# Queries and keys as two fp16 parts in 64 rows instead of three bf16 parts in 96

### What does this kernel compute?

```python
h = layernorm(x)                                  # 2048 x 256
q, k, v = split(h @ W_attn)                       # 16 x 16, 4 x 16, 4 x 64
q, k = rope(q), rope(k)
scores = einsum('bkgqd,bkld->bkgql', q, k) / 4.0
ctx = einsum('bkgql,bkle->bkgqe', softmax(scores), v)
x = x + ctx @ W_out + b_out
h = layernorm(x)
quantize = lambda w: clip(round(w / (mean(abs(w)) + 1e-8)), -1, 1)
out = x + (sigmoid(h @ quantize(w1).T) * (h @ quantize(w2).T)) @ quantize(w3).T
```

### What does the change do?

Queries and keys become two fp16 parts (a ScalarE copy, one GpSimd subtraction), four pairs of which stand in 64 rows. The maximum goes in as two fp16 parts in rows 64 and 65, whose partner rows in the keys hold 2^15; the shift of 8.3125 becomes the bias of the exponential, and a scale undoes the scaling of the weights. That scaling is new: the maximum over all weights gives a power of two (for the values alone before), by which VectorE multiplies all of W_attn on the chip before the first projection. The norm matmuls now run over 66 rows, the two added ones holding zeros. There are nine part slots instead of six and six slots of rotated tiles instead of three. The first block's queries and half keys are copied from the parts on the chip instead of from DRAM. The absolute values for the maximum were on ScalarE before and are so after.

```diff
 NB = NH * NC
 STEPS = NT // 2
-KROWS = 6 * DK
+KROWS = 4 * DK
 MROW = KROWS
-MPARTS = 3
+MPARTS = 2
 QROWS = KROWS + MPARTS
 SHIFT = 8.3125
 ACCW = 2 * DV + 1
@@ -37,16 +37,21 @@
 PAIRS = 2 * 4
 NI = NC * 3 + 2
 UVI = 6
-PSLOTS = 6
+Q0 = NC
+PSLOTS = 9
+WHOLE = 6
+MSTEP = 2.0 ** 15
 MAGIC = 12582912.0
 
-TERMS = [(0, 0), (0, 1), (1, 0), (1, 1), (0, 2), (2, 0)]
+TERMS = [(0, 0), (0, 1), (1, 0), (1, 1)]
 
 
 def layer(nc, x, w_qkv, w_out, b_out, w1t, w2t, w3t, cos_t, sin_t, ksin_t, ident, out):
-    q_parts = nc.dram_tensor("q_parts", (NH, 2, HF, NC, 3, 512), bf16, kind="Internal").ap()
-    k_parts = nc.dram_tensor("k_parts", (3, NKV * DK, L), bf16, kind="Internal").ap()
-    uv_parts = nc.dram_tensor("uv_parts", (2, 2 * NKV * DK, 3, 512), bf16, kind="Internal").ap()
+    q_parts = nc.dram_tensor("q_parts", (NH, 2, HF, NC, 2, 512), fp16, kind="Internal").ap()
+    k_parts = nc.dram_tensor("k_parts", (NKV * DK, 2, L), fp16, kind="Internal").ap()
...
@@ -274,20 +282,22 @@
                 if is_uv(i):
                     sp.dma_start(uv_parts[i - UVI], PT[:, i % PSLOTS, :, :]).then_inc(parts_out[i % PSLOTS], 16)
                 elif half is None:
-                    sp.dma_start(k_parts[:, :, j * 512:(j + 1) * 512].rearrange("q r n -> r q n"),
-                                 PT[0:64, i % PSLOTS, :, :]).then_inc(parts_out[i % PSLOTS], 16)
+                    sp.dma_start(k_parts[:, :, j * 512:(j + 1) * 512], PT[0:64, i % PSLOTS, :, :]).then_inc(parts_out[i % PSLOTS], 16)
                 else:
                     sp.dma_start(q_parts[:, half, :, j, :, :].rearrange("h f q n -> h f (q n)"),
                                  PT[:, i % PSLOTS, :, :].rearrange("p q n -> p (q n)")
                                  ).then_inc(parts_out[i % PSLOTS], 16)
 
             def rows_of(g):
-                return slice(DK * g, DK * (g + 1))
-
-            def keys_in(g, kvs, done):
-
-                sp.dma_start(KA[rows_of(g), :].rearrange("r (k t) -> r k t", k=NKV)[:, kvs, :],
-                             k_parts[TERMS[g][1]].rearrange("(k r) t -> r k t", k=NKV)[:, kvs, :]).then_inc(done, 16)
+
+                first = 2 * (g // 2)
+                return slice(DK * first + g - first, DK * (first + 2), 2)
+
+            def keys_in(kv, done):
+
+                for first in (0, 2):
+                    sp.dma_start(KA[DK * first:DK * (first + 2), kv * L:(kv + 1) * L],
+                                 k_parts[DK * kv:DK * (kv + 1), :, :]).then_inc(done, 16)
 
             def half_keys(kv):
 
@@ -296,6 +306,25 @@
                                  uv_parts[:, :, kp, :].rearrange("w (z k r) t -> r (w z) k t", z=2, k=NKV)[:, :, kv, :]
                                  ).then_inc(kb_in[kv % 2], 16)
 
+            def own_half_keys(w):
+
+                sp.wait_ge(low_p, UVI + w + 1)
+                for first in (0, 2):
+                    for z in range(2):
+                        sp.dma_start(KB[DK * first:DK * (first + 2), 2 * w + z, :],
+                                     PT[64 * z:64 * z + DK, (UVI + w) % PSLOTS, :, :]).then_inc(kb_own, 16)
+
+            def own_queries(half, part):
+
+                i = Q0 + half
+                if part == 0:
+                    sp.wait_ge(hi_a, i + 1)
+                else:
+                    sp.wait_ge(low_p, i + 1)
+                at = 2 * DK * part + 2 * HF * half
+                sp.dma_start(QC[at:at + 2 * HF, 0, :],
+                             PT[0:HF, i % PSLOTS, part:part + 1, :].to_broadcast([HF, 2, 512])).then_inc(q_own, 16)
+
             def queries_in(g, h0, h1, j0, j1, done):
 
                 for j in range(j0, j1):
@@ -303,27 +332,37 @@
                                  q_parts[h0:h1, :, :, j, TERMS[g][0], :].rearrange("a h f n -> (h f) a n")
                                  ).then_inc(done, 16)
 
+            def zeros(rows, done):
+
+                sp.dma_start(rows, zero_rows.to_broadcast([MPARTS, rows.shape[1], 512])).then_inc(done, 16)
+
+            sp.wait_ge(zr_set, 1)
+            sp.dma_start(zero_rows[:, 0, :], ZR).then_inc(zr_out, 16)
+            sp.wait_ge(zr_out, 16)
+            zeros(KB[MROW:MROW + MPARTS, :, :], zero_in)
+            zeros(QC[MROW:MROW + MPARTS, 0:2 * NC, :], zero_in)
             for i in range(NC):
                 send(i)
             for i in range(NC):
                 sp.wait_ge(*sent(i))
-            for g in range(len(TERMS)):
-                keys_in(g, slice(0, 1), k_in)
+            keys_in(0, k_in)
+            own_queries(0, 0)
+            own_queries(1, 0)
+            own_queries(0, 1)
+            own_queries(1, 1)
+            own_half_keys(0)
+            own_half_keys(1)
             for i in range(NC, NC + 4):
                 send(i)
 
             def first_queries(j):
 
-                i = NC + 2 * j if j == 0 else UVI + 2 * j
+                i = Q0 if j == 0 else NC + 2 + 2 * j
                 sp.wait_ge(*sent(i))
                 sp.wait_ge(*sent(i + 1))
                 for g in range(len(TERMS)):
-                    queries_in(g, 0, 2, j, j + 1, q_in[j])
-
-            first_queries(0)
-            sp.wait_ge(*sent(UVI))
-            sp.wait_ge(*sent(UVI + 1))
-            half_keys(0)
+                    queries_in(g, 0 if j else 1, 2, j, j + 1, q_in[j])
+
             for i in range(8, 12):
                 send(i)
             first_queries(1)
...
@@ -382,56 +433,26 @@
 
 
             nc.gpsimd.memset(ONES[:], 1.0).then_inc(ones_set, 1)
+            nc.gpsimd.memset(ZR, 0.0).then_inc(zr_set, 1)
             nc.gpsimd.memset(VP[:, :, :, DV:DV + 1], 1.0).then_inc(cst_set, 1)
             nc.gpsimd.memset(MP[:, :, :], 0.0).then_inc(cst_set, 1)
             nc.gpsimd.memset(WS[:, 6:7], MAGIC).then_inc(magic_set, 1)
             nc.gpsimd.memset(WS[:, 7:8], -MAGIC).then_inc(magic_set, 1)
             pool.wait_ge(cst_set, 2)
-            nc.gpsimd.memset(MP[:, :, MPARTS - 1:MPARTS], SHIFT).then_inc(cst_set, 1)
+            nc.gpsimd.memset(SH[:, :], SHIFT).then_inc(cst_set, 1)
             pool.wait_ge(cst_set, 3)
-            nc.gpsimd.memset(KA[MROW:MROW + MPARTS, :], 1.0).then_inc(k_ones, 1)
+            nc.gpsimd.memset(KA[MROW:MROW + MPARTS, :], MSTEP).then_inc(k_ones, 1)
             pool.wait_ge(k_ones, 1)
 
 
-            def remainder(i):
+            def low(i):
                 _, _, rows = rotated(i)
                 pool.wait_ge(hi_a, i + 1)
-                if i >= 3:
-                    pool.wait_ge(low_p, i - 2)
-                nc.gpsimd.tensor_tensor(RT[0:rows, 7 + i % 3, :], whole(i),
-                                        PT[0:rows, i % PSLOTS, 0, :], ALU.subtract).then_inc(rem_p, 1)
-
-            def low(i):
-                _, _, rows = rotated(i)
-                pool.wait_ge(mid_a, i + 1)
-                nc.gpsimd.tensor_tensor(PT[0:rows, i % PSLOTS, 2, :], RT[0:rows, 7 + i % 3, :],
-                                        PT[0:rows, i % PSLOTS, 1, :], ALU.subtract).then_inc(low_p, 1)
-
-            remainder(0)
-            remainder(1)
-            low(0)
-            remainder(2)
-            low(1)
-            low(2)
-            remainder(3)
-            low(3)
-            remainder(4)
-            remainder(5)
-            low(4)
-            low(5)
-            for i in range(6, 9):
-                remainder(i)
+                nc.gpsimd.tensor_tensor(PT[0:rows, i % PSLOTS, 1, :], whole(i), PT[0:rows, i % PSLOTS, 0, :],
+                                        ALU.subtract).then_inc(low_p, 1)
+
+            for i in range(NI):
                 low(i)
-            remainder(9)
-            remainder(10)
-            low(9)
-            remainder(11)
-            remainder(12)
-            low(10)
-            low(11)
-            remainder(13)
-            low(12)
-            low(13)
 
             for i in range(NI - PSLOTS, NI):
...
-            def mid(i):
-                _, _, rows = rotated(i)
-                act.wait_ge(rem_p, i + 1)
-                nc.scalar.copy(PT[0:rows, i % PSLOTS, 1, :], RT[0:rows, 7 + i % 3, :]).then_inc(mid_a, 1)
-
             def v_high(n):
 
-                act.wait_ge(vscale, 1)
                 act.wait_ge(v_ready, n + 1)
-                nc.scalar.activation(v_part(n, 0), v_of(n), ACT.Copy, scale=SC[:, 5:6]).then_inc(v_hi, 1)
+                nc.scalar.copy(v_part(n, 0), v_of(n)).then_inc(v_hi, 1)
 
             def square_root(at, done):
                 act.wait_ge(var_d, len(sqrts) + 1)
@@ -486,7 +505,7 @@
                 act.wait_ge(rs_ready, j // 2 + 1)
                 for n in range(4 * j, 4 * j + 4):
                     nc.scalar.activation(XN[:, n, :], XS[:, n, :], ACT.Identity, bias=RS[:, 6, n:n + 1],
-                                         scale=RS[:, 5, n:n + 1]).then_inc(xn_ready, 1)
+                                         scale=RS[:, 5, n:n + 1]).then_inc(xn_a, 1)
 
             def turned(j):
...
@@ -499,40 +518,31 @@
             normalise_rows(0)
             normalise_rows(1)
             turned(0)
```

(171 more changed lines are left out.)

12 lines of the change are left out of this document (5 added, 7 removed).

### What did one profiled run look like?

One profiled execution on the slowest core, in us unless ns is written; L12 is line 12 of the kernel. 1 busy time (PEld: TensorE's weight loads), 2 busy tenths in 40 slices (PEclk: granted clock), 3 DMA queues, 4 the chain that ended last, 5 costly groups with the idle time before them and its releaser, 6 DMA issues.

```text
span 1145.3 us, 29821 instructions
## 1 busy us (share of the span) xinstructions
PE 1095.7 (96%) x11290; PEld 785.9 (69%) x11290; DVE 1017.9 (89%) x2277; ACT 915.6 (80%) x1261; POOL 524.5 (46%) x552
## 2 busy tenths in 40 slices
PE   4869999999999999999999999999999999799898
PEld 2527777777777777777777777777777776587655
DVE  5779999999999999999999999999999998976575
ACT  5478888888888888888888888888888889665462
POOL 3645555555555555555555555555555554700000
PEclk9979999999999999999999999999999999899999
DMA  6341111233220000000000000000000000000001
GB/s 190 105 121 35 27 34 34 37 38 39 51 73 27 3 2 2 2 2 16 2 2 2 3 2 3 1 3 2 3 1 3 2 3 2 4 1 1 1 20 56
DMA packets 24131, 27.21 MB, mean 24 GB/s; under 512 B 6644, under 2 KB 21236, under 8 KB 23668
## 3 DMA queue, kind: packets, MB, share of 16 engines
q1 hardware_dynamic: 23988, 25.31, 9.2%
HBM read 18.28 MB, written 6.82 MB: 22 GB/s over the span
## 4 chain that ended last, share of the span: by engine, by line
PE 85%; DVE 6%; ACT 5%; issue 3%; DMA 1%; POOL 1%; SPq 0%; DVEq 0%; ACTq 0%; POOLq 0%
PE PS L1118 39%; PE PS L1109 19%; PE PS L1095 10%; PE PS L1085 9%; PE PS L1289 3%; PE PS L1248 2%; PE PS L1302 1%; DVE PR L857 1%; PE PS L1237 1%; ACT PF L488 1%; ACT PF L575 1%; ACT PF L640 1%; DVE AB L769 1%; PE PS L1058 0%; DVE QC L981 0%
## 5 line engine op out<-in xcount | busy, mean ns | idle before, releaser
L447 POOL TENSOR_TENSOR PR<-PF 128x448 f16<-128x448 f32 x496 | 462.8, 933 | 434.9 <-DVE PR L857 434.9
L1118 PE MATMUL PS<-VP,PF 128*128 128x129 f16 x4096 | 561.6, 221 | 1.3 <-DVE PR L857 1.2
L1118 PE MATMUL PS<-VP,PR 128*128 128x129 f16 x4096 | 558.8, 220 | 0.0
L575 ACT ACTIVATE PF<-PS 128x1024 f32<-128x1024 f32 x512 | 523.2, 1022 | 8.7 <-PE PS L1109 8.7
L857 DVE TENSOR_TENSOR PR<-PF 128x576 f16<-128x576 f32 (+1 forms) x512 | 456.4, 892 | 44.9 <-ACT PF L575 44.0
L1118 PEld LDWEIGHTS PS<-VP,PR 128*128 128x128 f16 x4096 | 400.5, 98 | 104.7 <-issue 0.5
L1118 PEld LDWEIGHTS PS<-VP,PF 128*128 128x128 bf16 x4096 | 401.0, 98 | 57.6 <-DVE PR L857 2.9
L551 ACT ACTIVATE AB<-PS 128x512 f32<-128x512 f32 x512 | 306.2, 598 | 99.6 <-DVE MX L769 73.1
L769 DVE CUSTOM_DVE_ANT_0 AB<-PS,AB 128x512 f32<-128x512 f32 x512 | 347.9, 680 | 13.1 <-PE PS L1095 5.3
L1109 PE MATMUL PS<-QC,KA 99*128 99x512 bf16 x1024 | 306.4, 380 | 6.0 <-ACT PF L575 3.9
L1085 PE MATMUL PS<-KB,QC 96*128 96x512 bf16 x256 | 99.3, 388 | 8.8 <-DMA KB<-uv_parts 3.7
(11 more groups left out here) (124 smaller groups left out, 718.3 us busy)
## 6 DMA issues: line engine op xcount, KB each, us to landing
QC<-MPT SPq DMA_DIRECT2D x252, 0.8 KB
q_parts<-PT SPq DMA_DIRECT2D x8, 384.0 KB, 3.4
QC<-q_parts SPq DMA_DIRECT2D x24, 128.0 KB, 4.7
XS<-x_dram SPq DMA_DIRECT2D x4, 512.0 KB, 6.2
out_dram<-XS SPq DMA_DIRECT2D x16, 128.0 KB, 1.7
QC<-q_parts SPq DMA_DIRECT2D x48, 32.0 KB, 1.9
QC<-q_parts SPq DMA_DIRECT2D x24, 64.0 KB, 2.8
KA<-k_parts SPq DMA_DIRECT2D x6, 192.0 KB, 4.0
```

Of the source, the lines that this page charges most:

```text
L447: nc.gpsimd.tensor_tensor(PR[:, s % 4, 0:width], PF[:, s % 4, 0:width], PHI[:, s % 4, 0:width], ALU.subtract).then_inc(r_pool, 1)
L575: nc.scalar.activation(PF[:, s % 4, :].rearrange("p (k n) -> p k n", k=2), SCO[:, 2 * (s % 2):2 * (s % 2) + 2, :], ACT.Exp).then_inc(e_don ...
L1118: last = nc.tensor.matmul(ACC[:, i, :], p[:, s % 4, col:col + P], VP[:, 2 * s + k, kv_of(b), 0:ACCW], start=(s == 0 and k == 0 and i % 2 = ...
```

### How fast was the old version?

| what | value |
|---|---|
| time, median of 3 runs | 1149.69 us (1148.86 to 1149.7) |
| the profiled execution's own time | 1147.13 us |
| its span | 1145.3 us |
| busy: TensorE, VectorE, ScalarE, GpSimd | 96%, 89%, 80%, 46% |
| 0 to 30 us: TensorE, VectorE, ScalarE busy | 14.45, 17.00, 15.88 us |
| 30 to 60 us | 24.62, 24.13, 13.06 us |
| 60 to 90 us | 23.07, 22.15, 22.82 us; granted clock 0.78 |
| 120 to 300 us | 180.00, 171.05, 157.58 us; granted clock 1.00 |
| 300 to 1045 us | 733.78, 693.67, 634.96 us; granted clock 0.99 |
| first projection (L1058) starts | 15.47 us |
| last rotation (L748) ends | about 60.9 us |
| first norm matmul (L1085) | 60.60 us, after 3.71 us of waiting for the read-back of the half keys |

### Did it help?

New time over old: 1.0114, so slower.

The changed kernel takes 1161.85 us (median of 4 runs, 1160.39 to 1163.18), the kernel before 1149.28 us on the same chip: a ratio of 1.0114 [1.0102, 1.0126], 12.6 us slower. The profiled spans, 1158.6 and 1145.3 us, differ by 13.3 us.

The account below looks back on a forecast made before the run. TensorE was taken to set the time from about 86 us to the end of attention, so only the start moves: 2.4 + 1.8 + 1.3 = 5.5 us gained, giving 1144.2 us, range 1139 to 1150.

Parts of the forecast that it names:

- the long loop keeps its length: Loop, over 80% of the time: TensorE's matmuls keep number and columns, rows cost nothing, so no change in time.
- ScalarE only loses work: Whole kernel: ScalarE, like GpSimd, was to lose work where it is not the limit; no gain counted for the loop.
- The start was to give 5.5 us: Before the loop runs full: gains of 2.4, 1.8 and 1.3 us were to sum to 5.5 us.
- The scaling of the weights: Ahead of the first projection: maximum (some 1.9 us), constant's arithmetic and scaling were to start it about 2 us after 15.5.
- The delay of the second normalising pass: In the start: second root behind the second turned tile, so the pass starts near 24 us instead of 20.96, 3 us later.
- The two copies and the table load ahead of the first norm: Between last rotation and first norm: copies of 0.61 and 0.51 us and a 1.28 us table load leave, 2.4 us gained.
- The net gain of 1.3 us in the rotations: Rotations in the start: no waits on GpSimd, VectorE idle 5.9 us between 30 and 60 us; 1.3 us net gain.
- The three copies between the first block's norms: Between the first block's norms: three ScalarE copies of 0.61 us each removed, 1.8 us gained.
- The prediction's own way to a slower kernel: Start: the 3 us delay passes whole through the projections and the removed copies were hidden, giving 1153 us; slower had chance 0.09.

### Why was the prediction wrong?

**The main cause was left out: the exponential's two new operands.** The prediction said that the long loop keeps its length and that ScalarE only loses work. The change also gives the exponential a bias tile and a scale tile, and the prediction named neither: ScalarE's busy time went from 915.6 to 986.5 us. Each tile adds some 90 ns: 1022 ns without, 1111 or 1112 with one, 1202 with both, 512 times. The kernel before, with nothing added but a tile of zeros and a tile of ones, took 1161.25 us, 1.0112 times the time before, against 1.0114 for the whole change. The changed kernel with both tiles taken off took 1149.92 us, and its blocks ran at the pace of before. ScalarE copies the accumulators once at the end of each block, and from the first to the last of these 64 copies it was 911.7 us again, against 923.8 with the tiles.

The Trainium skill has this price: the page "ScalarE: Activation LUTs", section "What ACT_TABLE_LOAD costs", says that each [128,1] pointer operand adds about 93 ns to an activation with immediate scale and bias. The trace agrees, with 90 and 91 ns.

**Why an engine with 12% idle time lengthens the loop.** ScalarE was busy 175.2 of 200 us before and 190.0 after, so it still has idle time. What counts is one path, once per block. At a block's end ScalarE also has the accumulators to copy, and behind that come one exponential, VectorE's half of the remainder, VectorE's maximum, and only then TensorE's second matmul of a pair for the row maximum (L1095, L1104 after). The prediction did not look at this path, since TensorE was busy 180.00 of 180 us. The rows of one such place, first before the change and then after (start us, us, engine, line; in brackets what was waited for):

```profile
531.05 1.02 ACT L575 ACTIVATE PF<-PS 128x1024 f32<-128x1024 f32 x1
...
532.11 0.76 DVE L857 TENSOR_TENSOR PR<-PF 128x576 f16<-128x576 f32 x1 [0.63 <-ACT PF L575]
...
532.78 0.68 DVE L769 CUSTOM_DVE_ANT_0 AB<-PS,AB 128x512 f32<-128x512 f32 x1
...
533.35 0.22 PE L1118 MATMUL PS<-VP,PF 128*128 128x129 f16 x1
533.40 0.22 PE L1118 MATMUL PS<-VP,PR 128*128 128x129 f16 x1
...
533.53 0.39 PE L1095 MATMUL PS<-KB,QC 96*128 96x512 bf16 x1
```

```profile
539.21 1.20 ACT L587 ACTIVATE PF<-PS,SH,ES 128x1024 f32<-128x1024 f32 x1
...
540.45 0.76 DVE L872 TENSOR_TENSOR PR<-PF 128x576 f16<-128x576 f32 x1 [0.81 <-ACT PF L587]
...
541.12 0.68 DVE L783 CUSTOM_DVE_ANT_0 AB<-PS,AB 128x512 f32<-128x512 f32 x1
...
541.52 0.22 PE L1127 MATMUL PS<-VP,PF 128*128 128x129 f16 x1
541.58 0.22 PE L1127 MATMUL PS<-VP,PR 128*128 128x129 f16 x1
...
541.87 0.39 PE L1104 MATMUL PS<-KB,QC 66*128 66x512 f16 x1
```

The last matmul begins 0.07 us after the end of the maximum in both (533.46 and 541.80 us). Before, it stands 0.13 us behind the matmul ahead of it, where these start 0.06 us apart. So TensorE waited for VectorE there before the change too, for 0.07 us. The record shows no gap, as each matmul's record is 0.22 us long and covers the pause: "busy all the time" was not "never waiting". With no slack left on the path, every ns added to the exponential passes through. The block period (median of 63) is 14.35 us before, 14.44 with one tile, 14.53 with both: the 0.18 us of one exponential, not of eight. With one tile the 63 blocks took 917.6 us, 5.9 more than before: half the price, half the loss. So two steps failed in the prediction's "so the long loop keeps its length". ScalarE's work per exponential was taken as unchanged. And from TensorE's matmuls, which did keep their length (382 ns each against 380), and its full busy share it was concluded that nothing else set the pace.

**The start was to give 5.5 us and cost 2.6 in the profiled executions.** Of its terms:

- The scaling of the weights was to put off the first projection by about 2 us. It came 0.7 us later, at 16.17 instead of 15.47 us; the maximum over all weights took 1.48 us, not some 1.9.
- The delay of the second normalising pass was right: expected near 24 us, measured 24.43 (23.63 with both tiles taken off and the start alike).
- The two copies and the table load ahead of the first norm, 2.4 us, did leave the chain, but only 1.3 us were had there: from the end of the last rotation to the first norm maximum it took 2.5 us before (62.8 to 65.33) and takes 1.2 now (64.1 to 65.28), the rest being TensorE's two matmuls at half clock. The text ahead of the prediction had taken 60.9 us, the end of the last rotation but one, for the end of them all.
- The net gain of 1.3 us in the rotations was wrong: they ended 1.2 us later than before. VectorE, free of its waits on GpSimd (1.9 us before), is still idle for 7.0 of the 30 us from 30 to 60 (5.9 before), 5.4 of it for the late projections. This loss and the 1.3 us of the term above cancel.
- The three copies between the first block's norms, 1.8 us, gave nothing. They had lain in ScalarE's waiting time: with them gone the next value projection began at 68.33 us, against 68.44 before, and ScalarE waits 3.80 us there for VectorE, which waits for TensorE's value projection, and that ran at 1.2 GHz, 3.62 us instead of 2.68.
- The slow clock of TensorE was left out of the sum. Between 60 and 95 us the granted clock was 0.81 before and 0.71 after. The norm matmul that ended a wait of 5.4 us without a matmul in the changed kernel, and of 3.7 us in the one before, ran at half speed in both (0.61 us against 0.38 at full speed). In a kernel without the tiles, without the scaling of the weights and with the second square root back in its old place (ahead of the copies of the second transposed tile), the first norm maximum came 3.1 us earlier than before, the clock of the stretch was 0.66, and the first accumulator copy still came 1.3 us later.

The prediction's own way to a slower kernel, a start delayed by 3 us that passes through whole to 1153 us, had the right sign for the wrong reason. Without the tiles, the changed kernel is 1.0019 times the time before, and with the second square root put back as well 0.9988: in the medians the rest of the change moves the time by less than 2 us to either side, the tiles by 12.

Differences of 1 to 2 us between single traces also arise without a change of the stretch in question. The kernel before, given only the tiles, had its first accumulator copy at 101.1 us instead of 99.4, with its first norm maximum, ahead of any exponential of the loop, already 0.9 us later. The tail behind the last copy took 134.2 and 134.3 us in two of the eight traces (the kernel before is one) and 132.7 to 132.9 in the other six, the kernel before with tiles among them; the two each had a stretch of 3.4 us at half clock in the tail, which the six had not. So nothing shows that the change shortened the tail, and the traces do not settle where in the kernel the 1.2 us below the time before (ratio 0.9988) were won. That the split work was halved shows in ScalarE and GpSimd (GpSimd busy 8.36 us instead of 16.11 between 60 and 95 us), and no gain in time was traced to it. Why the clock stayed low longer in the second slow stretch (80 to 91 us, 83 to 87 before) was not tried.

### What carries over to other kernels?

Count the operands of an instruction that runs hundreds of times, not only its elements: a bias or scale in a [128,1] tile, even of zeros and ones, cost 90 ns each on an exponential of 1022, and a shift that rode for nothing in a matmul row was moved into one. An engine that is busy for less than its neighbour can still set the period through latency, so look for the once-per-block path that passes through it before calling its idle time slack. A TensorE that reads 100% busy is no proof that it never waits: compare the starts of its matmuls, here 0.13 us apart where 0.06 is the rule, with the end of what they wait for. And before counting work removed from a start, see whether its engine was waiting for another one there, and at which clock TensorE runs in that stretch.

### What did the runs show of the hardware?

- A scale tile and a bias tile cost the same, 90 to 91 ns each, and add up: 1021, 1112 and 1111, 1202 ns for 128 x 1024 fp32 read from PSUM. A constant scale of 2^-10 cost nothing (1021 ns against 1022 without one).
- The loss in the loop was linear in the number of tiles: 911.7, 917.5 and 917.7, 923.8 us for 63 blocks.
- TensorE waited 0.07 us per block for VectorE in a stretch where it reads busy for 200.00 of 200 us: matmul records of 0.22 us that begin 0.06 us apart covered the pause.
- A start that reached its first norms 3.1 us sooner did not reach its first accumulator copy sooner, while the granted clock of the 35 us around it was 0.66 instead of 0.81. That the clock alone did this was not tested.
